# A two-layer block with two cross attentions: keys copied by VectorE, heads and scores interleaved by quarter, the mask added in place in PSUM, and new orders of the steps

## The chip, the cores and the metric

The kernel runs on one core of a Trainium2 chip. The metric is the device time of one execution in microseconds (us); before the change it is 3399.76 us, the median of 3 runs (3397.32 to 3403.19). Durations in the sections below come from one profiled execution.

## The reference

All data is fp32: 32 batch rows of 128 tokens with 256 features, and a context of the same shape. Four layers follow each other, each added to its input after a layer norm of it:

```
x = x + cross_attention_0(layernorm(x), ctx, ctx)                 # 16 heads of 16, biases, no mask
x = x + switch_head(layernorm(x))                                 # 8 heads, 8 experts, top 2 of 8 for values and outputs
x = x + attention_1(ctx, ctx, layernorm(x), mask)                 # the queries come from layernorm(x); mask on the keys
x = x + expert_ffn(layernorm(x))                                  # 8 experts, top 2, capacity 1.25, gelu
```

A cross attention computes, for each batch row:

```
Q = xn @ w_q.T + b_q;  K = ctx @ w_k.T + b_k;  V = ctx @ w_v.T + b_v      # 16 heads of 16 features
p = softmax(Q K.T / sqrt(16) + mask * -1e9)                               # the mask in the second one alone
x = x + (p V) @ w_o.T + b_o
```

## The kernel before

The change lies in one function, `cross_attention` (L35), which runs twice: as layer 0 from 29 to 425 us of the span and as layer 1, with `masked` true, from 2291 to 2697 us. The rest of the kernel is the same before and after.

A step of a loop handles one batch row `b`, and each engine has a list of its own, written out by hand in its `step` (PE L211, ACT L280, POOL L338, DVE L410). A step `i` mixes work on row `i` (scores and softmax), row `i+1` (projections) and row `i-1` (weighted values and output). The engines run through their lists in order and meet by semaphores alone; `steps` (L101) unrolls the first and last steps and loops over pairs of steps between them, as the two buffers `u` alternate. The DMA queue SP loads the transposed context `cT` two rows ahead, after the values of the row have been computed (L126).

The 16 heads are worked in four quarters of four heads. The PSUM tile `psS` has four banks, one for each quarter's scores (128 queries x 4 heads x 128 keys). Two heads share 32 partitions: a quarter's scores are two matmuls with 32 rows of contraction (`scores`, L168), in which the keys `kT` stand twice, once with the odd heads' features at zero and once with the even ones' (`parity`), so that one matmul gives two heads side by side. A quarter has its own 32 rows of the array (`tile_position`), that is its row tile. Matmuls in fp32 run as two passes, each a weight load and a matmul in the trace; the transposes take one.

For one row the work is: `normalise` (DVE) the tokens, `turn_tokens` (PE transposes into `psB`), `copy_xT` (ACT), `queries` (PE), `copy_q` (ACT, scale and bias); `keys` (PE into bank 0 of `psS`), `copy_k` (ACT, four instructions with bias and parity); `values` (PE into bank 1), `copy_v` (DVE); `scores`; `maximum` (DVE; with a mask, first an addition into the SBUF tile `ms`, L375, and the maximum of that); `exponentials` (ACT, four instructions a quarter with row sums, from PSUM or `ms`); `reciprocal` (DVE); `normalise` (POOL, L319, on the probabilities `pr`); `turn` (PE, four transposes of a quarter into one of the two banks of `psT`); `copy_pT` (DVE for quarters 0 and 2, ACT for 1 and 3); `heads` (L192: four matmuls of a quarter into its 32 columns of the array, its column tile); `copy_oT` (ACT); `output` (PE into bank 2); `add_output` (DVE, also the sum for the next layer norm); `mean_of`, `square_of`, `variance_of` (DVE) and `deviation` (POOL) give the next layer norm's numbers; `add_bias` (POOL) adds the output bias to `X`.

A bank of `psS` is overwritten by keys, values, output and the next scores. They wait on `s_read` (L92), which is the end of the exponentials without a mask, and the addition of the mask with one. The quarters of one kind share one semaphore, counted `b * NQ + q + 1`, and so must come in the order 0, 1, 2, 3.

Of the kernel before, what the change touches and what calls it, by code (L numbers as in the profile page):

```python
# [7 lines left out]
ALU = mybir.AluOpType  # L8
# [6 lines left out]
P = 128  # L15
NB, T, D = 32, 128, 256
KC = D // P
# [5 lines left out]
NQ = 4  # L23
# [11 lines left out]
def cross_attention(nc, layer, X, mv, rstd, expo, const, xw, xb, bvo, mneg, ctxT_dram, keep):  # L35
# [12 lines left out]
    with ExitStack() as ctx:  # L48
# [20 lines left out]
        sums = [sb(f"sums{u}", [P, 2]) for u in range(2)]  # L69
        mean, spare = sb("mean", [P, 1]), sb("spare", [P, D])  # L70
# [18 lines left out]
        s_done, s_masked, nm_ready = sem("s_done"), sem("s_masked"), sem("nm_ready")  # L89
        exp_done, rr_ready, pn_ready = sem("exp_done"), sem("rr_ready"), sem("pn_ready")  # L90
        p_turned, pT_even, pT_odd = sem("p_turned"), sem("pT_even"), sem("pT_odd")
# [5 lines left out]
        s_read = s_masked if masked else exp_done  # L97

        block = ctx.enter_context(nc.Block())

        def steps(eng, step, last, first=1):  # L101

            turns = (last - 3 - first) // 2
            for i in range(first):
                step(i, i % 2)
            with eng.Fori(0, turns) as k:
                step(k * 2 + first, 1)
                step(k * 2 + first + 1, 0)
            for i in range(2 * turns + first, last + 1):
                step(i, i % 2)  # L110

        def has_prev(i):
            return not isinstance(i, int) or i >= 1

        def has_cur(i):
            return not isinstance(i, int) or i < NB

        def has_next(i):
            return not isinstance(i, int) or i + 1 < NB
# [16 lines left out]
        def _(pe):  # L136
            def turn_tokens(b, u):
                pe.wait_ge(xn_ready, b + 1)
                for c in range(KC):
                    ins = nc.tensor.transpose(psB_t[:, c, :], xn[u][:, c * P:(c + 1) * P], ident)  # L140
# [14 lines left out]
            def keys(b, u):  # L155
                pe.wait_ge(ctx_in[u], (b - u) * 8 + 16)
                if not (isinstance(b, int) and b < 1):
                    pe.wait_ge(s_read, (b - 1) * NQ + 1)
                project(psK, 1, cT[u]).then_inc(k_done, 1)

            def values(b, u):
                if not (isinstance(b, int) and b < 1):
                    pe.wait_ge(s_read, (b - 1) * NQ + 2)
# [4 lines left out]
            def scores(b, u, q):  # L168
                if q == 0:
                    pe.wait_ge(q_ready, b + 1)  # L170
                    pe.wait_ge(k_ready, b + 1)
                elif q == 1:
                    pe.wait_ge(v_ready, b + 1)
                elif q == 2 and not (isinstance(b, int) and b < 2):
# [1751 lines left out]
```

## Time and profile before

| | |
|---|---|
| median of 3 runs | 3399.76 us |
| profiled execution | 3392.21 us, span 3390.4 us, mean granted TensorE clock 0.95 |
| busy share of the span | TensorE 90%, weight loads 76%, VectorE 66%, ScalarE 43%, GpSimd 45% |
| the two cross attentions | 29 to 425 us and 2291 to 2697 us |

In the rows, PE is TensorE's matmuls and PEld its weight loads, DVE VectorE, ACT ScalarE, POOL GpSimd. L179 is line 179 of the kernel. A row names what is written and read (out<-in), and `x16` is a count of instructions. The idle time that a row shows in brackets was spent before it, and behind the arrow stands what ended it; "issue" means that the engine waited for nothing that the profile shows. Matmul ends are modelled, so lengths on TensorE are best read from start to start.

### The profile page before, as it was taken

To read this page: it belongs to the slowest core of one execution; us is meant where nothing else is said; L and a number is where in the kernel's file an instruction comes from. 1 tells how busy PE (TensorE), PEld (TensorE's weight loads), DVE (VectorE), ACT (ScalarE), POOL (GpSimd) and SP (SyncE) were. 2 spreads that over 40 slices of the span, in tenths; PEclk is the share of its full clock that TensorE was granted. 3 is DMA by queue.
4 is the path that set the end of the run, shared out by engine and by line. 5 is a ranking of instruction groups with operands and counts; after the bars stand their busy time and mean duration, and the time that the engine had idled before them with its cause. 6 is when DMAs were issued, how large, how long until landed. Compare 5 with 4: busy or idle time off the path is not lost. (4 is left out here: it accounts for less than half of the span.)

```text
span 3390.4 us, 68996 instructions
## 1 busy us (share of the span) xinstructions
PE 3041.6 (90%) x18532; PEld 2580.2 (76%) x18532; DVE 2239.2 (66%) x6310; ACT 1474.3 (43%) x5204; POOL 1511.5 (45%) x1896
## 2 busy tenths in 40 slices
PE   5989869999999999999999999968888868999980
PEld 4777657888888888888888888856777668999980
DVE  4555438777777777777777777766777665555534
ACT  4888732333333333333333333327888613333320
POOL 3454443444444344444444444433444305666657
PEclk9999959999999999999999999989999859999995
DMA  2000041222122111222112111220000012222214
GB/s 83 11 11 11 7 146 56 69 78 82 69 69 69 69 69 69 72 79 79 69 69 69 69 69 69 75 84 18 11 11 11 23 48 83 81 80 70 81 45 145
DMA packets 113884, 209.63 MB, mean 62 GB/s; under 512 B 10690, under 2 KB 41668, under 8 KB 113220
## 3 DMA queue, kind: packets, MB, share of 16 engines
q1 hardware_dynamic: 106244, 188.56, 16.3%
q0 software_dynamic: 6912, 18.88, 2.0%
q8 instruction: 51, 0.84, 0.1%
q14 instruction: 101, 0.83, 0.1%
q10 hardware_dynamic: 576, 0.53, 0.1%
HBM read 142.91 MB, written 27.27 MB: 50 GB/s over the span
## 5 line engine op out<-in xcount | busy, mean ns | idle before, releaser
L989 DVE SCALAR_TENSOR_TENSOR X<-ea_psE,ea_gn,X 128x256 f32<-128x256 f32 x1536 | 613.7, 475 | 65.6 <-PE ea_psE L1065 47.1
L970 DVE SCALAR_TENSOR_TENSOR raw<-ea_psE,ea_G,raw 128x128 f32<-128x128 f32 x1536 | 439.7, 342 | 28.6 <-PE ea_psE L1037 25.6
L319 POOL TENSOR_TENSOR x_pr<-x_pr,x_rr 128x512 f32<-128x512 f32 x256 | 276.1, 1082 | 405.2 <-DVE x_rr L382 402.4
L904 POOL TENSOR_TENSOR raw<-raw 128x128 f32<-128x128 f32 x256 | 146.3, 571 | 667.3 <-DVE raw L970 667.3
L1037 PE MATMUL ea_psE<-W,xs 128*128 128x512 f32 x1536 | 407.8, 405 | 0.0
L1037 PE MATMUL ea_psE<-ea_W,xs 128*128 128x512 f32 x1536 | 407.7, 405 | 0.0
L1065 PE MATMUL ea_psE<-ea_W,ea_cs 128*128 128x512 f32 x1536 | 380.1, 400 | 0.0
L1065 PE MATMUL ea_psE<-W,ea_cs 128*128 128x512 f32 x1536 | 379.8, 400 | 0.0
L890 ACT ACTIVATE raw<-ea_psE,ea_gn 128x256 f32<-128x256 f32 x512 | 201.0, 475 | 332.6 <-PE ea_psE L1065 332.6
L1065 PEld LDWEIGHTS ea_psE<-ea_W,ea_cs 128*128 128x128 f32 x1536 | 280.7, 188 | 64.8 <-DVE X L989 1.0
L1065 PEld LDWEIGHTS ea_psE<-W,ea_cs 128*128 128x128 f32 x1536 | 281.0, 188 | 64.2
L1037 PEld LDWEIGHTS ea_psE<-ea_W,xs 128*128 128x128 f32 x1536 | 272.1, 189 | 49.8
L1037 PEld LDWEIGHTS ea_psE<-W,xs 128*128 128x128 f32 x1536 | 272.1, 189 | 49.7
L953 DVE TENSOR_REDUCE ea_nm<-ea_psM 128x1 f32<-128x128 f32 x256 | 74.1, 289 | 293.1 <-PE ea_psM L1046 292.3
L913 POOL TENSOR_TENSOR raw<-raw 128x256 f32<-128x256 f32 x256 | 189.6, 740 | 171.2 <-ACT raw L890 171.2
L1548 ACT ACTIVATE ff_hw<-ff_psH,ff_b1s 128x256 f32<-128x256 f32 x320 | 134.5, 472 | 276.2 <-PE ff_psH L1503 253.9
L1584 POOL TENSOR_TENSOR ff_hs<-ff_hw,ff_hs 128x512 fp32r<-128x512 f32 x160 | 231.2, 1463 | 43.0 <-DVE ff_hs L1608 42.3
L877 ACT ACTIVATE ea_pr<-ea_psM,ea_nm 128x128 f32<-128x128 f32 x256 | 94.2, 368 | 340.2 <-DVE ea_nm L953 340.2
L1503 PE MATMUL ff_psH<-ff_xs,ff_W 128*128 128x256 f32 x1920 | 226.4, 278 | 3.8 <-issue 3.8
L1517 PE MATMUL ff_psY<-ff_W,ff_hs 128*128 128x256 f32 x1920 | 228.5, 278 | 0.0
L1503 PEld LDWEIGHTS ff_psH<-ff_xs,ff_W 128*128 128x128 f32 x1920 | 222.7, 189 | 4.1 <-issue 4.1
L1608 DVE CAST ff_hs<-ff_hw 128x512 fp32r<-128x512 f32 x160 | 148.7, 948 | 114.7 <-ACT ff_hw L1548 114.7
(185 smaller groups left out, 5853.0 us busy)
## 6 DMA issues: line engine op xcount, KB each, us to landing
xs<-xs_dram SPq DMA_DIRECT2D x66, 1024.0 KB, 5.6
ea_stage<-in_hw SPq DMA_DIRECT2D x64, 288.0 KB, 5.4
ea_W<-ea_split SPq DMA_DIRECT2D x64, 288.0 KB, 2.5
W<-ea_split SPq DMA_DIRECT2D x64, 288.0 KB, 2.5
ff_stage<-in_fw SPq DMA_DIRECT2D x32, 512.0 KB, 4.1
y_dram<-ff_yr SPq DMA_DIRECT2D x40, 256.0 KB
x_cT<-in_ctxT SPq DMA_DIRECT2D x64, 128.0 KB, 2.0
xs_dram<-ei_xs SPq DMA_DIRECT2D x32, 256.0 KB, 2.0
```

The costliest lines, as they stand in the source:

```text
L319: nc.gpsimd.tensor_tensor(pr[u][:, q], pr[u][:, q], rr[u][:, q, :, None].to_broadcast([P, HQ, T]), ALU.mult).then_inc(pn_ready, 1)
L890: nc.scalar.activation(sc[b][e], psE[:, out_unit[b, LAST] % NK, e * D:(e + 1) * D], ACT.Copy, scale=gn[:, b, 2 * LAST + e:2 * LAST + e + 1 ...
L904: nc.gpsimd.tensor_tensor(vv[b], va[b][0], va[b][1], ALU.add).then_inc(v_done, 1)
L913: nc.gpsimd.tensor_tensor(sc[b][0], sc[b][0], sc[b][1], ALU.add).then_inc(paired, 1)
L970: ins = nc.vector.scalar_tensor_tensor(out=acc, in0=src, scalar=w, in1=acc, op0=ALU.mult, op1=ALU.add)
L989: nc.vector.scalar_tensor_tensor(out=xb, in0=src, scalar=gn[:, b, 2 * j + e:2 * j + e + 1], in1=xb, op0=ALU.mult, op1=ALU.add).then_inc(ad ...
L1037: ins = nc.tensor.matmul(out, xs[u][:, b, px, c, :], W[s][pw][:, col:col + 512], start=(k == 0), stop=(k == len(PARTS) * KC - 1))
L1065: ins = nc.tensor.matmul(out, cs[b][pc][:], W[s][pw][:, col:col + 512], start=(k == 0), stop=(k == len(PARTS) - 1))
L1503: ins = nc.tensor.matmul(psH[:, q, c2, :], W[s][pw][:, c * FF + f * P:c * FF + (f + 1) * P], xs[u][px][:, c, :], start=(k == 0), stop=(k = ...
L1517: ins = nc.tensor.matmul(psY[:, u, t, :], hs[u][ph][:, f, t * P:(t + 1) * P], W[s][pw][:, col:col + D], start=(k == 0), stop=(k == FC * le ...
L1584: nc.gpsimd.tensor_tensor(hs[u][1][:, part, :], hw[q][:], hs[u][0][:, part, :].bitcast(F32), ALU.subtract).then_inc(hl_done, 1)
L1608: nc.vector.tensor_copy(hs[u][0][:, q * HP:(q + 1) * HP, :], hw[q][:]).then_inc(hh_done, 1)
```

## The change

The diff touches `cross_attention` alone.

- `scores` takes two quarters at a time, 0 and 1, then 2 and 3, the two quarters' matmuls in turn. The first pair waits for queries, keys and values, the second for the output addition two rows back and for the exponentials of quarter 3 of the row before.
- `heads` waits for all four copies, and the quarter becomes the innermost loop, so that neighbouring matmuls belong to four column tiles.
- `copy_k` moves from ACT to DVE, as two `scalar_tensor_tensor` that add the bias and multiply by the parity; the tile `bk` and the four instructions that fill it go.
- `add_mask` adds the mask in PSUM, in the bank of the scores; maximum and exponentials read the bank. The tile `ms` goes. Keys, values, output and scores wait for exponentials in both layers.
- Each quarter gets its own semaphores, so that quarters may come in any order.
- Each engine has a new order, a further one for the masked layer (`step_masked`): there, GpSimd's quarters 2 and 3 and ScalarE's exponentials of quarter 3 fall into the next step, three of the four `copy_pT` are ScalarE's, and the first pair of scores stands at the end of TensorE's step.
- `steps` unrolls steps -2 to 3 and 30 to 35 and loops over 26 between them; `sums` and `mean` hold all rows.

```
-        ms = [sb(f"ms{u}", [P, NQ, HQ, T]) for u in range(2)] if masked else None
-        bk = sb("bk", [P, KC, 2])
+        BEHIND, AHEAD = 4, 2
+        def steps(eng, step):
+            for i in range(-AHEAD, BEHIND):
                 step(i, i % 2)
+            with eng.Fori(0, (NB - AHEAD - BEHIND) // 2) as k:
+                step(k * 2 + BEHIND, 0)
+                step(k * 2 + BEHIND + 1, 1)
+            for i in range(NB - AHEAD, NB + BEHIND):
                 step(i, i % 2)
+        def do(what, i, par, off, *args):
+            if not isinstance(i, int) or 0 <= i + off < NB:
+                what(i + off, (par + off) % 2, *args)
             def turn_tokens(b, u):
                 pe.wait_ge(xn_ready, b + 1)
+                if later(b, 1):
+                    pe.wait_ge(q_ready, b)
...
             def keys(b, u):
-                    pe.wait_ge(s_read, (b - 1) * NQ + 1)
+                    pe.wait_ge(exp_done[0], b)
             def values(b, u):
-                    pe.wait_ge(s_read, (b - 1) * NQ + 2)
+                    pe.wait_ge(exp_done[1], b)
+            def scores(b, u, q0):
+                if q0 == 0:
                     pe.wait_ge(q_ready, b + 1)
                     pe.wait_ge(k_ready, b + 1)
                     pe.wait_ge(v_ready, b + 1)
+                else:
+                    if later(b, 2):
+                        pe.wait_ge(x_added, b - 1)
+                    if later(b, 1):
+                        pe.wait_ge(exp_done[3], b)
                 for c in range(KC):
+                    for q in (q0, q0 + 1):
+                        ins = nc.tensor.matmul(psS[:, q, c * 2 * T:(c + 1) * 2 * T], qT[u][32 * q:32 * q + 32, c, :],
+                                               kT[u][32 * q:32 * q + 32, c, :, :], start=True, stop=True,
+                                               tile_position=(32 * q, 0))
+            def heads(b, u):
+                for q in range(NQ):
+                    pe.wait_ge(pT_ready[q], b + 1)
                 for c in range(KC):
                     for e in range(2):
+                        for q in range(NQ):
+                            ins = nc.tensor.matmul(psA_h[32 * q:32 * q + 32, c, :], vv[u][:, NQ * c + q, e, :],
+                                                   pT[q][:, 2 * c + e, :], start=(e == 0), stop=(e == 1),
+                                                   tile_position=(0, 32 * q))
             def output(b, u):
-                    pe.wait_ge(s_read, (b + 1) * NQ + 3)
+                    pe.wait_ge(exp_done[2], b + 2)
             def step(i, par):
+                do(scores, i, par, 0, 0)
+                do(turn_tokens, i, par, 1)
+                do(turn, i, par, -1, 0)
+                do(scores, i, par, 0, 2)
+                do(turn, i, par, -1, 1)
+                do(queries, i, par, 1)
+                do(turn, i, par, -1, 3)
+                do(turn, i, par, -1, 2)
+                do(keys, i, par, 1)
+                do(heads, i, par, -1)
+                do(values, i, par, 1)
+                do(output, i, par, -1)
+            def step_masked(i, par):
+                do(turn_tokens, i, par, 1)
+                do(turn, i, par, -1, 1)
+                do(scores, i, par, 0, 2)
+                do(queries, i, par, 1)
+                do(turn, i, par, -1, 0)
+                do(turn, i, par, -1, 3)
+                do(turn, i, par, -1, 2)
+                do(keys, i, par, 1)
+                do(heads, i, par, -1)
+                do(values, i, par, 1)
+                do(output, i, par, -1)
+                do(scores, i, par, 1, 0)
         def _(act):
             def exponentials(b, u, q):
-                src = ms[u] if masked else psS[:].rearrange("p q (h t) -> p q h t", h=HQ)
+                src = psS[:].rearrange("p q (h t) -> p q h t", h=HQ)
             def step(i, par):
+                do(copy_xT, i, par, 1)
+                do(exponentials, i, par, 0, 0)
+                do(copy_pT, i, par, -1, 1)
+                do(exponentials, i, par, 0, 2)
+                do(copy_pT, i, par, -1, 3)
+                do(exponentials, i, par, 0, 1)
+                do(copy_q, i, par, 1)
+                do(copy_oT, i, par, -1)
+                do(exponentials, i, par, 0, 3)
+            def step_masked(i, par):
+                do(copy_q, i, par, 0)
+                do(exponentials, i, par, -1, 3)
+                do(copy_xT, i, par, 1)
+                do(copy_pT, i, par, -1, 1)
+                do(exponentials, i, par, 0, 0)
+                do(copy_pT, i, par, -1, 0)
+                do(copy_pT, i, par, -1, 3)
+                do(exponentials, i, par, 0, 1)
+                do(exponentials, i, par, 0, 2)
+                do(copy_oT, i, par, -1)
         def _(pool):
             def step(i, par):
+                if masked:
+                    do(normalise, i, par, -1, 2)
+                    do(normalise, i, par, -1, 3)
+                    do(normalise, i, par, 0, 0)
+                    do(normalise, i, par, 0, 1)
+                else:
+                    for q in (0, 2, 1, 3):
+                        do(normalise, i, par, 0, q)
+                do(deviation, i, par, -3)
+                do(add_bias, i, par, 2)
         def _(dve):
+            def copy_k(b, u):
+                dve.wait_ge(k_done, b + 1)
+                for c in range(KC):
+                    ins = nc.vector.scalar_tensor_tensor(out=kT[u][:, c, :, :], in0=psK[:, c, None, :].to_broadcast([P, 2, T]),
+                                                         scalar=xb[:, 1, c:c + 1], in1=parity[:, :, None].to_broadcast([P, 2, T]),
+                                                         op0=ALU.add, op1=ALU.mult)
+                ins.then_inc(k_ready, 1)
+            def add_mask(b, u, q):
+                dve.wait_ge(s_done, b * NQ + q + 1)
+                src = psS[:].rearrange("p q (h t) -> p q h t", h=HQ)
+                nc.vector.tensor_tensor(src[:, q], src[:, q], mneg[:, None, :].to_broadcast([P, HQ, T]), ALU.add).then_inc(s_masked[q], 1)
             def step(i, par):
+                do(maximum, i, par, 0, 0)
+                do(maximum, i, par, 0, 1)
+                do(mean_of, i, par, -2)
+                do(reciprocal, i, par, -1, 3)
+                do(maximum, i, par, 0, 2)
+                do(maximum, i, par, 0, 3)
+                do(copy_pT, i, par, -1, 0)
+                do(reciprocal, i, par, 0, 0)
+                do(copy_pT, i, par, -1, 2)
+                do(reciprocal, i, par, 0, 2)
+                do(copy_k, i, par, 1)
+                do(normalise, i, par, 2)
+                do(square_of, i, par, -2)
+                do(reciprocal, i, par, 0, 1)
+                do(copy_v, i, par, 1)
+                do(variance_of, i, par, -2)
+                do(add_output, i, par, -1)
+            def step_masked(i, par):
+                do(add_output, i, par, -2)
+                do(add_mask, i, par, 0, 0)
+                do(reciprocal, i, par, -1, 3)
+                do(maximum, i, par, 0, 0)
+                do(add_mask, i, par, 0, 1)
+                do(normalise, i, par, 2)
+                do(add_mask, i, par, 0, 2)
+                do(reciprocal, i, par, 0, 0)
+                do(maximum, i, par, 0, 1)
+                do(mean_of, i, par, -2)
+                do(maximum, i, par, 0, 2)
+                do(copy_pT, i, par, -1, 2)
+                do(add_mask, i, par, 0, 3)
+                do(reciprocal, i, par, 0, 1)
+                do(copy_k, i, par, 1)
+                do(maximum, i, par, 0, 3)
+                do(copy_v, i, par, 1)
+                do(reciprocal, i, par, 0, 2)
+                do(square_of, i, par, -2)
+                do(variance_of, i, par, -2)
```

## Rows read from the trace of the kernel before

**Rows 1.** The page's busy time (us), share of the span and instructions of each engine.

```profile
PE 3041.6 (90%) x18532; PEld 2580.2 (76%) x18532; DVE 2239.2 (66%) x6310; ACT 1474.3 (43%) x5204; POOL 1511.5 (45%) x1896
```

**Rows 2.** Busy time by stretch: ten steps of each layer; then TensorE's granted clock, DMA.

```profile
100.00:218.85 118.85, 107.22 (x902) 88.25 (x901) 62.25 (x191) 95.77 (x422) 58.54 (x71) 1.00 0.04 11
2400.00:2521.90 121.90, 109.17 (x902) 88.12 (x901) 86.09 (x231) 99.93 (x422) 57.41 (x71) 1.00 0.03 11
```

**Rows 3.** Timeline (start us, length us, what): first scores of step 0 and 31, each layer.

```profile
37.52 0.72 PEld L179 LDWEIGHTS x_psS<-x_kT,x_qT 32*128 32x128 f32 x4 [1.39 <-ACT x_qT L253]
...
404.17 1.96 PEld L179 LDWEIGHTS x_psS<-x_kT,x_qT 32*128 32x128 f32 x16 [0.33 <-ACT x_qT L253]
...
2298.41 0.72 PEld L179 LDWEIGHTS x_psS<-x_kT,x_qT 32*128 32x128 f32 x4 [1.72 <-ACT x_qT L253]
...
2675.00 1.33 PEld L179 LDWEIGHTS x_psS<-x_kT,x_qT 32*128 32x128 f32 x16 [0.33 <-ACT x_qT L253]
```

**Rows 4.** Timeline of TensorE in one step of layer 0.

```profile
200.41 1.12 PE L179 MATMUL x_psS<-x_kT,x_qT 32*128 32x256 f32 x4
201.47 0.20 PEld L140 LDWEIGHTS x_psB<-consts,x_xn 128*128 128x128 f32 x2 [0.33 <-issue]
201.84 1.15 PE L179 MATMUL x_psS<-x_kT,x_qT 32*128 32x256 f32 x12
202.92 0.86 PEld L189 LDWEIGHTS x_psT<-consts,x_pr 128*128 128x128 f32 x8 [0.33 <-issue]
...
206.06 0.86 PEld L189 LDWEIGHTS x_psT<-consts,x_pr 128*128 128x128 f32 x8 [1.35 <-DVE x_pT L386]
206.89 0.97 PEld L147 LDWEIGHTS x_psS<-x_cT,xw 128*128 128x128 f32 x8
207.98 2.19 PEld L196 LDWEIGHTS x_psA<-x_pT,x_vv 128*32 128x32 f32 x32
210.37 0.73 PEld L165 LDWEIGHTS x_psS<-xw,x_cT 128*128 128x128 f32 x4 [0.20 <-issue]
...
212.30 0.72 PEld L179 LDWEIGHTS x_psS<-x_kT,x_qT 32*128 32x128 f32 x4 [0.33 <-ACT x_qT L253]
```

**Rows 5.** Busy time of the heads' instructions (L196) at their start, PE and PEld.

```profile
207.98:208.44 0.46, 0.46 (x4) 0.46 (x5) 1.00 0.00 0
```

**Rows 6.** ACT's busy time by stretch: exponentials in both layers, then key copies (L260).

```profile
100.00:218.85 118.85, 59.91 (x322) 1.00 0.04 11
2400.00:2521.90 121.90, 64.91 (x322) 1.00 0.03 11
...
100.00:218.85 118.85, 16.09 (x40) 1.00 0.04 11
```

**Rows 7.** Groups of DVE instructions (busy us, mean ns | idle before): ten steps, layer 0, then 1.

```profile
L378 DVE TENSOR_REDUCE x_nm<-x_psS 128x4 f32<-128x512 f32 x40 | 27.3, 687 | 11.6 <-PE x_psS L179 11.6
L386 DVE COPY x_pT<-x_psT 128x512 f32<-128x512 f32 x21 | 14.4, 686 | 3.9 <-PE x_psT L189 3.9
...
L367 DVE TENSOR_TENSOR x_vv<-x_psS,bvo 128x128 f32<-128x128 f32 x20 | 4.9, 286 | 36.6 <-PE x_psS L165 36.6
...
L393 DVE SCALAR_TENSOR_TENSOR X<-x_psS,X 128x256 f32 x10 | 4.2, 424 | 4.8 <-PE x_psS L208 4.8
...
L375 DVE TENSOR_TENSOR x_ms<-x_psS,mneg 128x512 f32<-128x512 f32 x41 | 28.1, 685 | 5.1 <-PE x_psS L179 5.1
L378 DVE TENSOR_REDUCE x_nm<-x_ms 128x4 f32<-128x512 f32 x40 | 27.4, 686 | 1.4
```

**Rows 8.** Groups of ACT and POOL instructions: ten steps of layer 0.

```profile
L274 ACT ACTIVATE x_pT<-x_psT 128x512 f32<-128x512 f32 x20 | 12.1, 602 | 0.8
L253 ACT ACTIVATE x_qT<-x_psB,xb 128x128 f32<-128x128 f32 x20 | 6.3, 379 | 0.0
L278 ACT ACTIVATE x_oT<-x_psA 128x256 f32<-128x256 f32 x10 | 3.8, 384 | 15.8 <-PE x_psA L196 15.8
...
L319 POOL TENSOR_TENSOR x_pr<-x_pr,x_rr 128x512 f32<-128x512 f32 x41 | 43.4, 1068 | 57.7 <-DVE x_rr L382 57.7
```

More of the change, by code:

```diff
@@ L96, in cross_attention, with later @@
         eps_added, rstd_done = sem("eps_added"), sem("rstd_done")
-        s_read = s_masked if masked else exp_done
         block = ctx.enter_context(nc.Block())
-        def steps(eng, step, last, first=1):
-            turns = (last - 3 - first) // 2
-            for i in range(first):
+        BEHIND, AHEAD = 4, 2
+        def steps(eng, step):
+            for i in range(-AHEAD, BEHIND):
                 step(i, i % 2)
[L106 to L109, printed above, removed]
+            with eng.Fori(0, (NB - AHEAD - BEHIND) // 2) as k:
+                step(k * 2 + BEHIND, 0)
+                step(k * 2 + BEHIND + 1, 1)
+            for i in range(NB - AHEAD, NB + BEHIND):
                 step(i, i % 2)
[L112 to L119, printed above, removed]
+        def do(what, i, par, off, *args):
+            if not isinstance(i, int) or 0 <= i + off < NB:
+                what(i + off, (par + off) % 2, *args)
+        def later(b, n):
+            return not isinstance(b, int) or b >= n
         @block.sync
@@ L250, in copy_q @@
                 act.wait_ge(q_done, b + 1)
+                if not later(b, 1):
+                    act.wait_ge(biases_set, 1)
                 for c in range(KC):
@@ L338, in step @@
             def step(i, par):
-                for q in range(NQ):
-                    normalise(i, par, q)
-                if not isinstance(i, int) or i >= 3:
-                    deviation(i - 3)
-                if not isinstance(i, int) or i + 2 < NB:
-                    add_bias(i + 2)
-            add_bias(0)
-            add_bias(1)
-            steps(pool, step, NB - 1, first=3)
-            for b in range(NB - 3, NB):
-                deviation(b)
+                if masked:
[8 more added lines that the diff above has]
+                do(add_bias, i, par, 2)
+            steps(pool, step)
             pool.wait_ge(rstd_done, NB)
@@ L355, in normalise @@
             def normalise(b, u):
-                if not (isinstance(b, int) and b < 2):
+                if later(b, 2):
                     dve.wait_ge(x_turned, b - 1)
@@ L447, in step @@
-                cur(reciprocal, 2)
-                if not isinstance(i, int) or i + 2 < NB:
-                    normalise(i + 2, par)
-                if has_next(i):
-                    copy_v(i + 1, 1 - par)
-                if has_prev(i):
-                    add_output(i - 1, 1 - par)
-            nc.vector.tensor_scalar(xb[:, 0, :], xb[:, 0, :], XSCALE, None, ALU.mult).then_inc(biases_set, 1)
-            for c in range(KC):
-                for e in range(2):
-                    nc.vector.tensor_tensor(bk[:, c, e:e + 1], xb[:, 1, c:c + 1], parity[:, e:e + 1], ALU.mult).then_inc(biases_set, 1)
```

199 lines of the change are left out of this document (46 added, 153 removed).

## The prediction, written before the change was run

> **What bounds the kernel now.** Read first the page's busy shares: TensorE is the fullest engine [rows 1]. Then the busy time by stretch, ten steps of each cross attention: TensorE works some 107 of 118.85 us and 109 of 121.9, at a granted clock of 1.00 (the 2.4 GHz level), while VectorE, ScalarE and GpSimd have room [rows 2]. The stages hold 32 steps each, one per batch row. From the first quarter's scores of step 0 to those of step 31 are 404.17-37.52 us in layer 0 and 2675.00-2298.41 in layer 1 [rows 3]: 11.83 and 12.15 us a step. So the question is what one step of TensorE consists of; the timeline of a layer 0 step tells [rows 4]. The weight loads of one piece follow the other at once, and the one long wait is 1.35 us before the third transposition, for VectorE's copy of the first. The heads' 32 passes hold 2.39 us (207.98 to 210.37); in their first 0.46 us only 4 matmuls run, one at a time [rows 5]. A pass alone thus takes 0.11 us, 32 of them in series 3.5, and the 2.19 us of loads mean 1.6 at once.
>
> Pieces that I use, all start to start from [rows 4]: a set of scores 1.07; tokens' transposes to scores 0.37 (0.27 to a transposition); four transposes of one quarter's probabilities 0.42 (8 passes in 0.83), 0.53 before scores; keys to heads 1.09, that is 8 x 0.11 and 0.2 to a new tile form, so 0.89 for a projection that none follows; values and output to the next scores 1.92.
>
> **The scores in pairs: nothing.** Before, quarter 0 ran alone and quarters 1 to 3 together, 1.12 and 1.15 us, because different row tiles run side by side [rows 4]. Two pairs are again two such sets, 2 x 1.07, with as many changes of form.
>
> **The heads with the quarter innermost: -1.3 us a step.** Eight passes of one tile stand in a row before; the next tile starts only 0.46 us later. With neighbours in four different tiles all may start nearly together, as the three row tiles of scores do: 8 x 0.11 + 0.2 for the change of form = 1.07 in place of 2.39. Bounds: two tiles at a time, which is all that the heads' own rows show, 16 x 0.11 + 0.2 = 1.96; wholly in series 3.7. I take 1.07, by the scores' row, where 12 matmuls take the time of 4. 
>
> **Keys on VectorE.** ScalarE loses 16.1 us per ten steps [rows 6]. VectorE gains two 128x256 scalar_tensor_tensor; the nearest row is the same form in add_output, 424 ns [rows 7], so 0.85; bounds 0.69 (512 elements in one instruction) and 1.14 (four of copy_v's 286 ns). VectorE's idle time ahead of the values hides it in the layout below, where keys are ready 2 us before the next scores; without that cover it would cost 0.85 a step, 26 us a layer. The further semaphores, one for each quarter, and the longer straight-line ends of the loops add no instruction to an engine's step; I count them at nothing.
>
> **The step's orders, layer 0.** I lay the step out from the start of its first pair (0), with row durations and 0.04 us from one engine to the next. Scores 0,1 are in PSUM at 1.12. VectorE: maximum 0 to 1.85 (0.69 [rows 7]), maximum 1 to 2.46. TensorE: tokens at 1.07, transposition 0 of the previous row at 1.34, scores 2,3 at 1.87, transposition 1 at 2.94, done at 3.6 (0.6 from first weights to the end of the last matmul). Then queries 3.4, transposition 3 at 4.3. ScalarE: exponentials 0 from 1.9 to 3.4 (59.9/40 = 1.5 us a quarter [rows 6], the next instruction 0.1 earlier); copy of transposition 1 from 3.64 to 4.24 (0.60); exponentials 2 from 4.14; copy 3 from 5.54; exponentials 1 from 6.04 to 7.54. VectorE's copy 0 stands behind maxima 2 and 3 and ends at 4.95, so transposition 2 starts at 5.0, keys 5.4, heads 6.5 (VectorE's copy 2 is done at 6.4). Heads would let the values go at 7.57; their bank waits for exponentials 1, 7.58. Output waits for ScalarE's copy of the heads: behind two query copies of 0.38 that overlap, it takes 0.38 more and is ready at 8.5, when its turn comes [rows 8]. The next step begins at 7.58+1.92 = **9.5**. The new wait of the first pair for the values: values done at 8.7, two copies, ready at 9.2; behind it on TensorE stand tokens and transpositions, which nobody needs for another microsecond. The heads' single wait for all four copies costs nothing either, as the last copy is at 6.4. GpSimd's normalisations 0, 2, 1 of 1.07 us follow their reciprocals from 5.1, 6.5 and 8.1 [rows 8]; the fourth (its reciprocal stands behind the next step's maximum 1) ends 3.6 us into the next step, needed at 4.3. The rest of its list fits in, as it is busy for under 6 us of a step [rows 2]. The wait of 1.35 us shrinks to 0.2 in transposition 2. SP's loads keep their wait and place.
>
> **Layer 1.** The mask written in place is one 685 ns instruction as before [rows 7]; no row that I read shows VectorE writing PSUM, so I bound its surplus by -0.08 (ScalarE's copy of that size takes 0.60 [rows 8]) and +0.3 (a further 286 ns instruction), and take 0, since a maximum read from PSUM takes 687 and one from SBUF 686 [rows 7]. The Trainium skill (VectorE: DVE Perf Modes, Specifications) places VectorE nearer SBUF and ScalarE nearer PSUM, which speaks against an in-place mask; by it each surplus on the first mask comes onto the path, 31 x 0.3 = 9 us at my upper bound, and the sum would be 3259. Exponentials from PSUM: 59.9 instead of 64.9 us per 40 [rows 6], -0.13 each. The banks are now free only after the exponentials, so keys, values, output and scores 2,3 wait for ScalarE. Layout: mask 0 1.17 to 1.85, maximum 0 1.9 to 2.58, exponentials 0 2.6 to 4.1; mask 2 at 3.4 and reciprocal 0 at 4.2 hold maximum 1 to 4.9; ScalarE waits for transposition 0 (behind queries, done 4.5): copy 0 4.53 to 5.13, copy 3 to 5.63, exponentials 1 from 5.53, 2 from 6.93 to 8.43, heads' copy 8.33 to 8.71, query copies to 9.36, then the late exponentials 3, done 1.1 us into the next step, before scores 2,3 need the bank at 1.87. TensorE: transposition 2 waits for copy 0 until 5.17, keys 5.6, heads 6.7, values 7.8, output at 8.75 by ScalarE's copy, next step 1.06 later, **9.8**. The copied values are there at 9.5. VectorE's list ends at about 10.0 with add_output before the mask at 11. No engine is full: ScalarE 99.9-15.9-5.0+6.0 = 85 us per ten steps, VectorE 86.1-6.8+8.5 = 88, of 98.
>
> **The sum.** Layer 0: 31 x (11.83-9.5) = 72. Layer 1: 31 x (12.15-9.8) = 73. After the last scores each stage still has two sets of heads: 4 x 1.3 = 5. The stages' beginnings, constants in 10 us, I count at nothing. Together 150. The profiled execution took 3392.21 us around its span of 3390.4 and becomes 3242; the median of the runs, 3399.76, lies 7.5 above it and becomes **3250**. The dearest doubt is in ScalarE's order, in which each 0.3 us of wait per step and layer is 19 us: own range 3222 to 3285.
>
> **Rivals.**
> 1. Heads two tiles wide (for it: no row shows more column tiles at once; against: the row tiles). Heads end at 6.5+1.96 = 8.46 and 8.66, steps 10.4 and 10.6: 31 x (1.43+1.55)+2 = 94, **3305**.
> 2. Heads as before, 2.39: the change does not do what it says. Steps 6.5+2.39+1.92 = 10.8 and 11.0, 31 x (1.03+1.15) = 67, **3333**. For it: nothing but that neighbouring instructions of the heads are not seen interleaved.
> 3. TensorE alone bounds: its pieces sum to 9.1 in each layer (no wait for exponentials). 31 x (2.73+3.05)+5 = 184, **3215**. Against it: ScalarE's chain above, which waits on maximum, exponentials and copies in turn.
> 4. Slower: alternating tiles makes the heads' passes wait for each other, 32 x 0.11 + 0.2 = 3.7 us. Steps 6.5+3.7+1.92 = 12.1 and 12.3, 31 x (0.27+0.15) = 13, and 1.3 for each of 4 in the ends: **3418**; if a change of tile costs the 0.1 of a change of form as well, 3.2 us more a step, 200 us. It decides from 3.4 us of heads on. Against it: the scores' rows.
>
> **How the numbers follow.** Forecast 0.70, rival 1 0.12, rival 2 0.06, rival 3 0.07, rival 4 0.05. A measurement here cannot tell 0.2% (7 us) from no change. Rivals 1 to 3 are faster by more, rival 4 slower; a little of the forecast's and rival 4's weight lies on no change: faster 0.94, same 0.02, slower 0.04. The range takes in rival 1's price and the better part of the way to rival 3: 3220 to 3305.
>
> **What would show it.** Heads' weight loads of 0.9 us with 32 in a row (rival 1: 1.8; rival 2: 2.2; rival 4: over 3); scores of successive rows 9.5 and 9.8 apart; before the values in layer 0 a wait of TensorE for exponentials, before output in layer 1 one for ScalarE's copy of the heads; masks still near 0.69 and the late exponentials at 1.5 a quarter in layer 1; keys' copies near 0.42 on VectorE. Wrong is the forecast if the steps lie over 10.1 with heads near 1: then a wait in the new orders is longer than laid out, and its row names the engine.

## The result, and the profile after

The changed kernel takes **3254.05 us** (median of 4 runs, 3252.77 to 3255.92), beside 3399.64 for the kernel before in the same comparison (4 runs, 3397.32 to 3403.19): a ratio of **0.957, interval 0.9555 to 0.9588**. The forecast was 3250. The profiled execution took 3253.12 us around a span of 3251.2, so 139.2 us of the 145.6 are seen in the spans.

The page's busy time of the changed kernel (us, share of the span, instructions), against [rows 1]:

```profile
PE 2959.7 (91%) x18532; PEld 2496.5 (77%) x18532; DVE 2277.9 (70%) x6398; ACT 1370.1 (42%) x4980; POOL 1501.8 (46%) x1896
```

TensorE runs as many instructions as before in 82 us less of busy time. ScalarE has lost 104 us and VectorE has gained 39. Ten steps of each layer, by stretch (us; busy of PE, PEld, DVE, ACT, POOL with counts; granted clock, DMA share, GB/s), against [rows 2]:

```profile
101.20:198.00 96.80, 95.22 (x903) 75.16 (x903) 69.20 (x211) 78.90 (x382) 55.32 (x72) 1.00 0.05 14
2400.00:2499.00 99.00, 94.09 (x902) 74.20 (x901) 93.40 (x241) 84.23 (x391) 56.95 (x70) 1.00 0.05 13
```

In layer 0 TensorE is now busy for 95 of 97 us: almost nothing is left there but its own work. In layer 1, 5 us of idle time remain, and VectorE is at 93 of 99. The clock stands at the 2.4 GHz level in all four windows, so it has no part in the difference between them.

It has a part in the totals, through the second step of a stage. In layer 0's first step TensorE works 5.77 of 8.08 us, with waits of 1.83 and 1.04; in the second it is busy nearly throughout, and in this run part of that step ran at the 1.2 GHz level: 12.49 us where the next takes 9.61. In layer 1 of this run the second step kept the high level and took 9.88; in experiment 6, which leaves layer 1 as it is, it did not, and took 14.12. By stretch (us; busy of PE; clock, DMA), layer 0 here and layer 1 of experiment 6:

```profile
45.71:58.20 12.49, 12.37 (x91) 0.73 0.04 12
```

```profile
2234.22:2248.34 14.12, 14.10 (x91) 0.64 0.03 10
```

In the kernel before, layer 1's second step took 13.72 us at 0.75, for a steady 12.19. So a stage's total moves by up to some 4 us from run to run, and the steady steps are what to compare. The first scores of steps 0 and 31, timeline of TensorE's weight loads (start, length, what), against [rows 3]:

```profile
37.63 0.76 PEld L183 LDWEIGHTS x_psS<-x_kT,x_qT 32*128 32x128 f32 x8 [1.18 <-issue]
...
338.16 0.73 PEld L183 LDWEIGHTS x_psS<-x_kT,x_qT 32*128 32x128 f32 x8 [0.33 <-issue]
...
2231.44 0.76 PEld L183 LDWEIGHTS x_psS<-x_kT,x_qT 32*128 32x128 f32 x8 [1.36 <-issue]
...
2537.06 0.73 PEld L183 LDWEIGHTS x_psS<-x_kT,x_qT 32*128 32x128 f32 x8 [0.33 <-issue]
```

Layer 0's 31 steps fell from 366.6 to 300.5 us (66.1), layer 1's from 376.6 to 305.6 (71.0). The rest of the span is 139.2 - 137.1 = 2.1 us shorter. Below, "a step" is the mean of steps 8 to 24 in the middle of a stage: 11.89 and 12.19 before, **9.67 and 9.91** after.

One step of layer 0 after the change, TensorE's weight loads, against [rows 4]:

```profile
183.64 0.73 PEld L183 LDWEIGHTS x_psS<-x_kT,x_qT 32*128 32x128 f32 x8 [0.33 <-issue]
184.70 0.20 PEld L143 LDWEIGHTS x_psB<-consts,x_xn 128*128 128x128 f32 x2 [0.33 <-issue]
184.87 0.47 PEld L194 LDWEIGHTS x_psT<-consts,x_pr 128*128 128x128 f32 x4
185.50 0.73 PEld L183 LDWEIGHTS x_psS<-x_kT,x_qT 32*128 32x128 f32 x8 [0.17 <-issue]
186.57 0.42 PEld L194 LDWEIGHTS x_psT<-consts,x_pr 128*128 128x128 f32 x4 [0.33 <-issue]
186.95 0.97 PEld L150 LDWEIGHTS x_psB<-x_xT,xw 128*128 128x128 f32 x8
187.97 0.42 PEld L194 LDWEIGHTS x_psT<-consts,x_pr 128*128 128x128 f32 x4
188.67 0.42 PEld L194 LDWEIGHTS x_psT<-consts,x_pr 128*128 128x128 f32 x4 [0.28 <-issue]
189.06 0.97 PEld L150 LDWEIGHTS x_psS<-x_cT,xw 128*128 128x128 f32 x8
190.28 0.84 PEld L203 LDWEIGHTS x_psA<-x_pT,x_vv 128*32 128x32 f32 x32 [0.25 <-issue]
191.32 0.73 PEld L168 LDWEIGHTS x_psS<-xw,x_cT 128*128 128x128 f32 x4 [0.20 <-ACT x_pr L267]
192.08 0.84 PEld L215 LDWEIGHTS x_psS<-xw,x_oT 128*128 128x128 f32 x4
193.25 0.84 PEld L183 LDWEIGHTS x_psS<-x_kT,x_qT 32*128 32x128 f32 x8 [0.33 <-issue]
```

Look at the heads (L203): from their first weights to the values' (L168) it is 1.04 us, where the rows of before have 2.39. The wait of 1.35 us before the third transposition is gone; no bracket is over 0.33. Then look at the last line: this step's successor issues its first scores in 0.84 us instead of 0.73. Every second step does, and steps of 9.61 and 9.72 us take turns. The loop holds two rows, which would fit its jump, but layer 1 and experiment 1 have the same loop, and there every step issues them in 0.73; the cause stays open.

The heads' first 0.46 us, busy time of L203 alone (PE, PEld), against [rows 5]:

```profile
180.67:181.13 0.46, 0.43 (x16) 0.46 (x20) 1.00 0.00 0
```

Sixteen matmuls and twenty weight loads, where there were four and five. Four tiles work at once. The Trainium skill (TensorE: Matmul & The Clock Gate, Step-by-step: what each phase is for) says that fourfold column tiling reads over eight streaming buses. That fits four tiles at once, 1.04 us for 32 passes whose loads take 109 ns each (0.84 us of loads); the buses themselves show in no row.

One step of layer 1, rows of the four engines that decide it:

```profile
2408.26 0.73 PEld L183 LDWEIGHTS x_psS<-x_kT,x_qT 32*128 32x128 f32 x8 [0.33 <-issue]
2408.49 1.22 POOL L314 TENSOR_TENSOR x_pr<-x_pr,x_rr 128x512 f32<-128x512 f32 x1
...
2408.94 0.79 DVE L418 TENSOR_SCALAR mv<-x_sums  x1
...
2409.64 0.42 DVE L403 SCALAR_TENSOR_TENSOR X<-x_psS,X 128x256 f32 x1
...
2409.99 0.69 DVE L379 TENSOR_TENSOR x_psS<-x_psS,mneg 128x512 f32<-128x512 f32 x1
...
2411.44 0.37 ACT L267 ACTIVATE x_pr<-x_psS,x_nm 128x128 f32<-128x128 f32 x1 [0.61 <-DVE x_nm L388]
...
2412.82 1.09 ACT L273 ACTIVATE x_pT<-x_psT 128x512 f32<-128x512 f32 x2
...
2416.53 0.45 ACT L277 ACTIVATE x_oT<-x_psA 128x256 f32<-128x256 f32 x1
...
2417.03 0.81 PEld L215 LDWEIGHTS x_psS<-xw,x_oT 128*128 128x128 f32 x4
...
2418.17 0.73 PEld L183 LDWEIGHTS x_psS<-x_kT,x_qT 32*128 32x128 f32 x8 [0.33 <-issue]
```

The step closes as laid out: output (2417.03, 8.77 into the step) starts when ScalarE's copy of the heads is there, and the next scores follow 1.14 later. Its first half ran differently. VectorE's variance (L418), an instruction on 128x2 numbers, holds the engine for 0.79 us, add_output (L403) starts only 1.38 into the step, and the first mask begins at 1.73 instead of the 1.17 of the layout.

### The profile page after: what moved, and what is told of

It is laid out like the page before. It is cut to its first block and busy times, and to the rows that moved or that the text cites. A ratio compares the mean times of both kernels' runs of the same rounds, so it can differ in the third digit from the quotient of the medians.

```text
span 3251.2 us, 68677 instructions
## 1 busy us (share of the span) xinstructions
PE 2959.7 (91%) x18532; PEld 2496.5 (77%) x18532; DVE 2277.9 (70%) x6398; ACT 1370.1 (42%) x4980; POOL 1501.8 (46%) x1896
## 5 line engine op out<-in xcount | busy, mean ns | idle before, releaser
L267 ACT ACTIVATE x_pr<-x_psS,x_nm 128x128 f32<-128x128 f32 x1024 | 367.5, 403 | 20.3 <-DVE x_nm L388 20.2
L267 ACT ACTIVATION_READ_ACCUMULATOR x_pr<-x_psS,x_nm 128x1 f32 x1024 | 249.9, 244 | 0.0
```

The source lines that it names most:

```text
L267: ins = nc.scalar.activation(pr[u][:, q, j, :], src[:, q, j, :], ACT.Exp, bias=nm[u][:, q, j:j + 1], accum_out=rs[u][:, q, j:j + 1])
```

## The experiments

Each is the changed kernel with one edit (6 has two, 8 several), except the second, which is the kernel before with one edit. The kernel before took 3397.78 us beside the first four and 3400.92 beside the last four (9 runs each). Medians (of two runs for 1 and 2, four for 3, five for the others), ratios to before and steps:

| edit | us | ratio, interval | step, layers 0 / 1 |
|---|---|---|---|
| (the change itself) | 3254.05 | 0.9571, 0.9555 to 0.9588 | 9.67 / 9.91 |
| 1 heads, quarter outermost again | 3340.19 | 0.9829, 0.9811 to 0.9847 | 10.96 / 11.20 |
| 2 before, heads' quarter innermost | 3341.89 | 0.9834, 0.9816 to 0.9852 | 10.51 / 11.62 |
| 3 keys back on ScalarE | 3292.49 | 0.9690, 0.9675 to 0.9704 | 9.88 / 10.67 |
| 4 scores' pairs by quarter | 3255.28 | 0.9578, 0.9565 to 0.9592 | 9.66 / 9.91 |
| 5 masked scores in SBUF | 3263.98 | 0.9600, 0.9587 to 0.9613 | 9.67 / 10.09 |
| 6 copy 0 before maximum 3, layer 0 | 3248.31 | 0.9556, 0.9543 to 0.9570 | 9.49 / 9.91 |
| 7 variance later, layer 1 | 3255.25 | 0.9566, 0.9553 to 0.9580 | 9.67 / 9.85 |
| 8 6, 7 and new orders in layer 1 | 3244.22 | 0.9541, 0.9528 to 0.9554 | 9.50 / 9.68 |

**1. What the heads' order is worth in the new kernel.**

```diff
-                for c in range(KC):
-                    for e in range(2):
-                        for q in range(NQ):
+                for q in range(NQ):
+                    for c in range(KC):
+                        for e in range(2):
```

> The changed kernel with one part undone: the heads' loops run quarter by quarter again, all else stays. Theory (the interleaved heads are the larger half of the gain, and they lie on the path of every step): the heads hold TensorE 2.39 us from their first weights to the values again, against 1.04 now, and values follow them at once in both layers: steps 9.66+1.35 = 11.0 and 9.9+1.35 = 11.25 us, 62 x 1.33 + 5 = +87 us, about 3341. Rival (the orders and the keys' move brought the gain, the heads' time would be hidden behind ScalarE's exponentials): at most +20 us, below 3275.

3340.19 us. The heads are back at their old length (timeline of the weight loads):

```profile
206.61 2.19 PEld L203 LDWEIGHTS x_psA<-x_pT,x_vv 128*32 128x32 f32 x32 [0.25 <-issue]
209.01 0.73 PEld L168 LDWEIGHTS x_psS<-xw,x_cT 128*128 128x128 f32 x4 [0.20 <-issue]
```

2.40 us from heads to values, 1.36 more than interleaved, and the steps are 1.29 and 1.29 longer: in the new orders next to nothing hides the heads. This one loop order carries 86 of the 146 us; with it taken out, the other parts together are still worth 58 (3397.78 - 3340.19).

**2. The same edit alone, on the kernel before.**

```diff
-            def heads(b, u, q):
-                pe.wait_ge((pT_even, pT_odd)[q % 2], b * 2 + q // 2 + 1)
+            def heads(b, u):
+                pe.wait_ge(pT_even, b * 2 + 2)
+                pe.wait_ge(pT_odd, b * 2 + 2)
                 for c in range(KC):
                     for e in range(2):
...
+                        for q in range(NQ):
...
-                    for q in range(NQ):
-                        heads(i - 1, 1 - par, q)
+                    heads(i - 1, 1 - par)
```

> The kernel before with one part done alone: the heads' quarters interleaved. Theory: TensorE gains 1.32 us a step where it is the bound; ScalarE's key and query copies behind the heads then come last before the next scores, so about 10.6 us a step in layer 0 and 11.05 in layer 1: 31 x (1.25+1.1) + 5 = -78 us, about 3320. Rival (without the new orders the time comes back as a wait for copies): less than -40, above 3360.

3341.89 us (its two runs are 8.7 apart): a miss, between the two. Layer 0 gained the whole 1.38 us a step, layer 1 only 0.57. Layer 1's heads there, timeline of TensorE:

```profile
2407.42 0.97 PEld L147 LDWEIGHTS x_psS<-x_cT,xw 128*128 128x128 f32 x8
2409.28 0.84 PEld L198 LDWEIGHTS x_psA<-x_pT,x_vv 128*32 128x32 f32 x32 [0.89 <-issue]
...
2409.31 1.08 PE L198 MATMUL x_psA<-x_pT,x_vv 128*32 128x128 f32 x32 [0.72 <-ACT x_pT L275]
```

A new wait of 0.89 us stands before the heads, and the matmuls' bracket names its end, ScalarE's copy. By quarter the heads could begin with quarter 0 and needed the last quarter's copy some 1.6 us later (three quarters of 2.19); interleaved, they need all four at once, and in the old order ScalarE's last copy lies behind exponentials. 1.35 saved less the wait, 0.89 - 0.12 (what lies between keys and heads without it), is 0.58, the 0.57 measured. So the edit is worth 56 us in the old orders (3397.78 - 3341.89) and 86 in the new ones.

**3. The keys' copies back on ScalarE**, behind its copy of the heads, as four activations.

```diff
...
+            def copy_k(b, u):
+                act.wait_ge(k_done, b + 1)
...
+                for c in range(KC):
+                    for e in range(2):
+                        ins = nc.scalar.activation(kT[u][:, c, e, :], psK[:, c, :], ACT.Identity, bias=bk[:, c, e:e + 1], scale=parity[:, e:e + 1])
...
                 do(copy_oT, i, par, -1)
+                do(copy_k, i, par, 1)
...
-                do(copy_k, i, par, 1)
...
```

> The changed kernel with the keys copied by ScalarE again (four instructions, behind its copy of the heads, the best free place in its order). Theory (ScalarE's chain closes the step, so 1.6 us more of it comes through where there is no slack): in layer 0 keys ready at 9.85 instead of 7.5 in the step, step 9.9 for 9.66, +8 us; in layer 1 queries come behind the keys, ready at 10.9, step 10.95 for 9.9, +32 us: together about 3294. Rival (the keys' move is hidden either way): 3254 +- 4.

3292.49 us, as expected: the move is worth 38 us in these orders, of which the steps show 30, most of it in layer 1. What the new orders are worth alone, without this move and the heads, was not run. Where it shows, timeline of layer 1:

```profile
2429.69 1.57 ACT L270 ACTIVATE x_kT<-x_psS,x_bk,consts 128x128 f32<-128x128 f32 x4
...
2431.83 0.73 PEld L184 LDWEIGHTS x_psS<-x_kT,x_qT 32*128 32x128 f32 x8 [1.16 <-ACT x_qT L261]
```

ScalarE's four key copies take 1.57 us, its query copies stand behind them, and the next row's first scores wait for those: 1.16 us before them, where 0.33 stands in the changed kernel.

**4. The scores' pairs by quarter.**

```diff
-                for c in range(KC):
-                    for q in (q0, q0 + 1):
+                for q in (q0, q0 + 1):
+                    for c in range(KC):
```

> The changed kernel with the two quarters of a pair one after the other in the scores instead of in turn. Theory (four passes of a tile are taken in at once, so the row tiles run side by side in either order): a pair still 1.07 us from its first weights to the next work, 3254 +- 4. Rival (a tile's passes must stand next to another tile's to overlap): the pair takes 0.86 us more, twice a step, +100 us.

3255.28 us: no difference. A quarter has four passes in a row here, where the heads had eight. [rows 5] show four matmuls before the next tile starts, which would fit a limit between the two; that was not tried.

**5. The masked scores in SBUF, as before**, the maxima and exponentials reading them there.

```diff
+        ms = [sb(f"ms{u}", [P, NQ, HQ, T]) for u in range(2)] if masked else None
...
-                src = psS[:].rearrange("p q (h t) -> p q h t", h=HQ)
+                src = ms[u] if masked else psS[:].rearrange("p q (h t) -> p q h t", h=HQ)
...
-                nc.vector.tensor_tensor(src[:, q], src[:, q], mneg[:, None, :].to_broadcast([P, HQ, T]), ALU.add).then_inc(s_masked[q], 1)
+                nc.vector.tensor_tensor(ms[u][:, q], src[:, q], mneg[:, None, :].to_broadcast([P, HQ, T]), ALU.add).then_inc(s_masked[q], 1)
...
-                src = psS[:].rearrange("p q (h t) -> p q h t", h=HQ)
+                src = ms[u] if masked else psS[:].rearrange("p q (h t) -> p q h t", h=HQ)
```

> The changed kernel with the masked scores written to an SBUF tile again, from which maxima and exponentials read; waits and orders stay. Theory (the addition costs VectorE the same either way, 0.69 us; exponentials from SBUF take 0.13 us a quarter longer, and exponentials 1 and 2 lie on layer 1's path): layer 1's step 9.9+0.26 to 0.39, +8 to +12 us, about 3264. Rival (VectorE works the slower on PSUM, so in place costs time): 3254 or less.

3263.98 us, 10 us lost: the expected time, but in part by luck. The step grew by 0.19 us, less than the 0.26 to 0.39 expected, and 31 of that are 6 us. In the run that was profiled the second steps of the two stages took 13.98 and 14.10 us at the lower clock, for 12.49 and 9.88 in the changed kernel's; that the other 4 us of the medians come from there fits, but is not shown. VectorE's masks as a group, ten layer 1 steps (busy us, mean ns | idle before) of the changed kernel:

```profile
L379 DVE TENSOR_TENSOR x_psS<-x_psS,mneg 128x512 f32<-128x512 f32 x40 | 27.6, 690 | 0.0
```

and of this run:

```profile
L380 DVE TENSOR_TENSOR x_ms<-x_psS,mneg 128x512 f32<-128x512 f32 x40 | 27.3, 681 | 0.0
```

VectorE is the same either way, 690 and 681 ns for a mask. The exponentials are not: ScalarE's busy time in them over ten steps of the changed kernel:

```profile
2400.00:2499.07 99.07, 60.08 (x320) 1.00 0.05 13
```

and of this run:

```profile
2400.00:2500.93 100.93, 64.81 (x322) 1.00 0.04 13
```

With eight instructions to a quarter that is 1.50 us a quarter from PSUM and 1.61 from SBUF, so 0.43 a step on the engine whose chain closes the step; 0.19 of it is seen in the step.

**6. VectorE's copy 0 ahead of maximum 3 in layer 0**, and the heads' waits in the order in which the copies land.

```diff
-                for q in range(NQ):
+                for q in (0, 1, 3, 2):
                     pe.wait_ge(pT_ready[q], b + 1)
...
                 do(maximum, i, par, 0, 2)
-                do(maximum, i, par, 0, 3)
                 do(copy_pT, i, par, -1, 0)
+                do(maximum, i, par, 0, 3)
```

> The changed kernel with two small changes of order: in layer 0 VectorE copies transposition 0 ahead of maximum 3 instead of behind it, and the heads wait for quarter 2's copy last. Theory (in layer 0 the values now follow the heads, which wait for VectorE's copy 2, which waits for transposition 2, which waits for VectorE's copy 0): heads some 0.3 us earlier, then exponentials 1 bound the values; step 9.66 to about 9.5, -3 to -6 us, about 3249. Rival (exponentials 1 bound the values already, as predicted): no change, 3254 +- 2.

3248.31 us in the median; its runs spread (3246.78 to 3256.44) and its interval overlaps the change's, so the step is the evidence: 9.49 us, 0.17 less. (The profiled run is the slowest of them, with second steps of 12.37 and 14.12 us.) Layer 0, timeline of ScalarE and weight loads:

```profile
181.48 0.73 PEld L183 LDWEIGHTS x_psS<-x_kT,x_qT 32*128 32x128 f32 x8 [0.33 <-issue]
...
187.80 0.84 PEld L203 LDWEIGHTS x_psA<-x_pT,x_vv 128*32 128x32 f32 x32 [0.19 <-issue]
...
188.72 0.26 ACT L267 ACTIVATION_READ_ACCUMULATOR x_pr<-x_psS,x_nm 128x1 f32 x1
...
189.03 0.73 PEld L168 LDWEIGHTS x_psS<-xw,x_cT 128*128 128x128 f32 x4 [0.39 <-ACT x_pr L267]
```

The heads start 6.32 into the step instead of 6.64, and now the values do wait for the exponentials of quarter 1 (done at 188.98): 0.39 before them where a change of form alone has 0.20. The values start at 7.55. Compare the same bracket in the changed kernel: it names ScalarE there too, with 0.20, but the exponentials had been done for 0.18 us (191.14, 7.50 into the step). The 0.20 is the change of form, as in [rows 4] and in experiment 1, where "issue" stands in the bracket.

**7. The variance at another place of VectorE's list in layer 1.**

```diff
                 do(copy_pT, i, par, -1, 2)
+                do(variance_of, i, par, -3)
                 do(add_mask, i, par, 0, 3)
...
                 do(square_of, i, par, -2)
-                do(variance_of, i, par, -2)
```

> The changed kernel with layer 1's variance (0.79 us there, for a 128x2 operation) taken three rows back and moved to a place at which GpSimd rests, so that add_output and the first mask start 0.5 us earlier. Theory (the late first mask is off the path, as ScalarE's copy 0 waits for transposition 0 until about the same time): 0 to -3 us, 3252. Rival (the first mask starts layer 1's chain): -0.5 us a step, 3239. If the variance waits for GpSimd, it falls to about 0.16 us there.

3255.25 us: no difference that its interval shows, and 0.06 us a step. The instruction itself became short, and the first mask came at its laid-out place (1.17 into the step). Timeline of layer 1, a step from 2399.85:

```profile
2404.27 1.04 POOL L314 TENSOR_TENSOR x_pr<-x_pr,x_rr 128x512 f32<-128x512 f32 x1 [1.36 <-DVE x_rr L392]
2404.42 1.08 ACT L273 ACTIVATE x_pT<-x_psT 128x512 f32<-128x512 f32 x2 [0.44 <-PE x_psT L194]
...
2406.43 0.16 DVE L418 TENSOR_SCALAR mv<-x_sums  x1
```

0.16 us here, with GpSimd idle, 0.79 in the changed kernel. So the long variance was real and its cost on the end nearly nothing: ScalarE's copy 0 now waits 0.44 us for a transposition behind the queries and starts 4.57 into the step, where it had started at 4.56 without a wait. The late mask only filled that wait.

**8. A version with the waits taken out one by one**: 6 and 7, and in layer 1 transposition 0 ahead of the queries, exponentials 1 ahead of copy 3, maximum 1 ahead of mask 2, the normalisation after maximum 2.

```diff
-                do(queries, i, par, 1)
                 do(turn, i, par, -1, 0)
+                do(queries, i, par, 1)
...
-                do(copy_pT, i, par, -1, 3)
                 do(exponentials, i, par, 0, 1)
+                do(copy_pT, i, par, -1, 3)
...
-                do(normalise, i, par, 2)
+                do(mean_of, i, par, -2)
+                do(maximum, i, par, 0, 1)
                 do(add_mask, i, par, 0, 2)
                 do(reciprocal, i, par, 0, 0)
-                do(maximum, i, par, 0, 1)
-                do(mean_of, i, par, -2)
                 do(maximum, i, par, 0, 2)
+                do(normalise, i, par, 2)
...
```

> Both changes above, and in layer 1 transposition 0 ahead of the queries, ScalarE's exponentials 1 ahead of copy 3, VectorE's maximum 1 ahead of mask 2 and the tokens' normalisation behind maximum 2. Theory (layer 1's chain is mask 0, maximum 0, then ScalarE's list without a gap: exponentials 0, copy 0, exponentials 1, copy 3, exponentials 2, heads' copy, then output): without ScalarE's waits the output starts at about 8.3 instead of 8.8 in the step, step 9.4; with layer 0's gain -16 to -22 us, about 3235. Rival (VectorE, 88 us in ten steps, closes the step first): layer 1 stays near 9.9, 3249.

3244.22 us (3242.33 to 3245.73), ratio 0.9541: faster than the change by 0.3%, but short of the expected 3235. Layer 1's step came to 9.68 instead of 9.4. Its heads, timeline:

```profile
2406.85 0.64 ACT L273 ACTIVATE x_pT<-x_psT 128x512 f32<-128x512 f32 x1
...
2407.71 0.84 PEld L203 LDWEIGHTS x_psA<-x_pT,x_vv 128*32 128x32 f32 x32 [0.63 <-issue]
```

The heads wait for ScalarE's copy 3 (done at 2407.49), with 0.63 us before them, and I had myself put that copy behind the exponentials of quarter 1.

## Why the prediction came out as it did, step by step

**Heads: as forecast.** 1.04 us for the 1.07 taken from the scores' row; the bounds were 1.96 and 3.7. Rivals 1, 2 and 4 fall by this row, and experiment 1 prices rival 2: 3340 measured, 3333 worked out.

**The heads' single wait for all four copies: the step that failed.** It was to cost nothing. In layer 0's steady steps the last copy, VectorE's copy 2, was done at 6.42 by the trace, the 6.4 of the layout, but the heads start at 6.64: 0.22 after it, with two wait instructions of 51 ns each (L199) on TensorE's sequencer between them, and 0.14 later than its 6.5. The exponentials 1 were done at 7.50 for the 7.54 laid out, so the heads and not they let the values go, at 7.68 for the 7.58 forecast. With 1.93 to the next scores that is 9.61, and with 0.11 in every second step (open, above) 9.67, where 9.5 was forecast. Layer 0 is 6 us short (66.1 for 72). Against steps of 9.5, the 29 from the third on lost 4.5; the second lost 3.0, nearly all by the clock, a term that the prediction put at nothing with the stages' beginnings; the first, 8.08 long, gave 1.4 back. Experiment 6, which changes the copies' order and the waits' order together, gives 9.49 with the exponentials closing the step; how much each of the two has of it was not tried. The largest share of the same wait, on the kernel before, is in experiment 2, and it is seen in the ends as well. Timeline of the weight loads behind layer 0's last step, before and after:

```profile
417.24 0.86 PEld L189 LDWEIGHTS x_psT<-consts,x_pr 128*128 128x128 f32 x8 [2.05 <-POOL x_pr L319]
418.26 2.19 PEld L196 LDWEIGHTS x_psA<-x_pT,x_vv 128*32 128x32 f32 x32 [0.17 <-issue]
421.20 0.73 PEld L208 LDWEIGHTS x_psS<-xw,x_oT 128*128 128x128 f32 x4 [0.74 <-ACT x_oT L278]
```

```profile
349.24 0.86 PEld L194 LDWEIGHTS x_psT<-consts,x_pr 128*128 128x128 f32 x8 [1.28 <-POOL x_pr L314]
351.29 0.84 PEld L203 LDWEIGHTS x_psA<-x_pT,x_vv 128*32 128x32 f32 x32 [1.19 <-issue]
352.89 0.73 PEld L215 LDWEIGHTS x_psS<-xw,x_oT 128*128 128x128 f32 x4 [0.76 <-ACT x_oT L277]
```

From transposition to output 3.96 us became 3.65: of the 1.34 saved in this set of heads, 1.03 went into the wait before them. Even so the ends came out as forecast in sum. From the first scores of step 31 to the start of the last output addition 18.20 us became 15.90 in layer 0 and 19.01 became 16.26 in layer 1, 5.05 for the 5 forecast; part of layer 1's share is the clock, which was granted at 0.91 in that stretch before and at 1.00 after. The rest of the span, nearly all of it code that the change leaves alone, became 2.9 us longer.

**Layer 1: the right chain, a size off.** Heads' copy ready at 8.72 (8.71 forecast), output at 8.77 (8.75), then 1.14 for 1.06: 9.91 for 9.8, and 71.0 us for 73. That it is no further off is in part luck of the profiled runs: the second step kept the high clock after, and did not before. On the way two terms were mis-sized, and slack took them up: add_output was laid at 0.2 to 0.6 and came at 1.38, so the first mask stood at 1.73 and exponentials 0 at 3.18 for 2.6. Copy 0 behind them still started at 4.56, where the layout has it start at 4.53 behind its transposition; experiment 7 shows how little the delay cost.

**Masks in place, exponentials from PSUM: as forecast**, 0 and -0.13 (0.11 measured by experiment 5). The Trainium skill (VectorE: DVE Perf Modes, Specifications) places VectorE nearer SBUF; here the trace shows 690 ns in PSUM and 681 to SBUF, 9 ns.

**Keys: as forecast in kind.** Two copies take 0.88 us together (0.85 forecast), hidden behind heads and values. That they are off ScalarE is worth 38 us by experiment 3; the prediction had this inside the orders and gave it no price of its own. **Pairs: nothing.** A set of scores still has 1.06 or 1.07 us to the next work (183.64 to 184.70, 185.50 to 186.57); experiment 4 shows that the order within a pair does not matter either.

**Rival 3**, TensorE alone, was 3215. Layer 0 is close to it in kind, as TensorE is busy for 98% of the time, but its steps of 9.61 hold more than the sum of 9.1: 0.28 before the last transposition, 0.13 before the heads beyond the usual 0.12, and 0.12 more in the queries. "Busy" does not show waits of that size.

**The rest.** The median fell 6.4 us more than the span. The run that was profiled lies 0.9 under the median of after, and 7.5 under it before; that difference, not the kernel, brought 3250 so near to 3254, and that was luck: the spans alone fell 139 of the 150 forecast (6 missing in layer 0, 2 in layer 1, 2.9 outside the steps and ends).

## What to carry to other kernels

Where passes of several column tiles stand tile after tile, put the tile in the innermost loop: here 32 passes went from 2.39 to 1.04 us, and the time fell by 56 us in the old orders and 86 in the new. It makes the inputs of all tiles due at the first pass, so give the copies that feed it an order in which none is late, or part of the gain stands as a wait in front. Lay such a step out engine by engine before reordering, with some 0.2 us (0.16 and 0.22 here) ahead of a piece that waits on several semaphores. And weigh small differences by the steady steps: here one second step at the lower clock cost up to 4 us, nearly what the steps of experiments 5 and 6 show in a whole run (6 and 5 us).

## What the runs showed of the hardware that I had not expected

A tiny VectorE instruction can take five times its length by what runs beside it. The variance took 0.79 us in layer 1's place in the changed kernel, while GpSimd's normalisation ran, and ended at 2409.73, within 0.02 us of GpSimd's end (2408.49 + 1.22); it took 0.16 with GpSimd idle. Two other places agree: in layer 0 it took 0.39 us before the change and 0.20 after, and each time it ended 0.02 to 0.03 us after a GpSimd normalisation that was running when it began. Square, right before it, took 0.81 in layer 1, where GpSimd's add_bias was running when it began, and 0.48 in layer 0 with GpSimd idle.

The order of starting matters: in layer 1 of the kernel before, where a normalisation began 0.16 us behind square, square took 0.45, and the normalisation 1.19 instead of 1.04. The normalisation of 1.22 us beside the long variance had likewise begun under the end of square. The Trainium skill (SBUF — State Buffer, Who interferes with whom) says that the two engines share a pair of ports, which some VectorE instructions contend for, those with two inputs in SBUF and some forms of TENSOR_SCALAR among them, and that whoever comes first has it while the other blocks. The variance's ends and the order agree; square's 0.81 is less than a full wait for add_bias (0.53) and its own 0.45 would make. That the ports are the cause is inferred, as the runs changed the place alone.
